# Padded B in two regions cleared once, C rows in sixteen DRAM copies, and x^T issued ahead of the last C rows, in a selective-scan block on one Trainium2 core

## What was changed

Padded B is no longer kept whole in DRAM. bt_d keeps the 32 written places of a row alone. Two regions of one chunk each (band_d) have full rows; they are cleared in the setup, and in the scan each chunk's 32 places are copied into one of them ahead of the loads of dm, which read from there. The clears of the front pass are gone. The front pass also stores the C rows of each chunk in sixteen copies (c_d), and each copy is read by eight partitions. In the scan the C transfers 2 and 3 of a chunk are issued in the chunk's first group, behind x^T, dt and xs, where they were issued in the last group of the chunk before.

```diff
@@ setup @@
+                for e in range(2):
+                    for h in range(2):
+                        sp.dma_start(band_d[e, h, 0:1, :], zeros[0:1, :]).then_inc(s_zero, 16)
+                        sp.dma_start(band_d[e, h, 1:CH + 1, :].rearrange("(s p) n -> p s n", p=P),
+                                     bcast(zeros[:, 0:1], [(0, SUB), (1, BAND)])).then_inc(s_zero, 16)
@@ front @@
-                def clear_b(b, k):
-                    for h in range(2):
-                        sp.dma_start(bt_d[h, b, bass.ds(k * CH + 1, CH), :],
-                                     bass.AP(tensor=bt_d.tensor, offset=0, ap=[(0, CH), (1, BT)])).then_inc(s_btz, 16)
...
-                        clear_b((ch + 1) // NCH, (ch + 1) % NCH)
                         sp.wait_ge(s_xn, ch * SUB + SUB)
                         sp.dma_start(x[:, :, :], t_in["x"][bass.ts(after, CH), :].rearrange("(s p) d -> p s d", p=P))\
                             .then_inc(s_x, 16)
...
                         sp.dma_start(xp_d[b, :, bass.ds(k * CH + 1, CH)], xp[:, :]).then_inc(s_xpo, 16)
+                        sp.dma_start(c_d[:, b, k, :].rearrange("r (n t) -> n r t", t=CH),
+                                     bcast(xp[1 + NS:NX, 0:1], [(0, COPIES), (1, CH)])).then_inc(s_xpo, 16)
@@ scan @@
+                def fill_band(c, b, k):
+                    for h in range(2):
+                        sp.dma_start(band_d[c % 2, h, :, 0:2 * NS], bt_d[h, b, bass.ds(k * CH, CH + 1), :],
+                                     allow_slow_non_contiguous=True).then_inc(s_band, 16)
+
-                def load_b(b, k, i):
+                def load_b(c, i):
                     for r, part in enumerate((0, 1, 0)):
-                        src = bt_d[part, b, bass.ds(k * CH + BLK * EACH * i, BLK + 1), NS:2 * NS]
+                        src = band_d[c % 2, part, bass.ds(BLK * EACH * i, BLK + 1), NS:2 * NS]
...
                 def load_c(b, k, i):
-                    row = xp_d[b, 1 + NS + 4 * i:5 + NS + 4 * i, bass.ds(k * CH + 1, CH)]
-                    sp.dma_start(cc[:, 4 * i:4 * i + 4, :], row.partition_broadcast(P)).then_inc(s_cc[i], 16)
+                    src = c_d[:, b, k, 4 * i * CH:(4 * i + 4) * CH]
+                    sp.dma_start(cc[:, 4 * i:4 * i + 4, :].rearrange("p n t -> p (n t)"),
+                                 bass.AP(tensor=src.tensor, offset=src.offset,
+                                         ap=[tuple(src.ap[0]), (0, P // COPIES), (1, 4 * CH)])).then_inc(s_cc[i], 16)
...
                             load_dt_xs(*at(m + 1))
+                            if m == 0:
+                                if ch > 0:
+                                    for i in range(2, 4):
+                                        sp.wait_ge(s_q, pairs(ch, 4 * i + 4 - NS))
+                                        load_c(b, k, i)
+                                    sp.wait_ge(s_dm[PIECES - 1], 48 * ch)
+                                fill_band(ch + 1, b1, k1)
                             sp.wait_ge(s_n, summed(ch, NS * m))
                             load_w((m + 1) % MD)
                             if m == MD - 2:
+                                sp.wait_ge(s_band, 32 * (ch + 2))
                                 sp.wait_ge(s_dps, ch * STEPS + NBLK * (m + 1) + EACH)
-                                load_b(b1, k1, 0)
+                                load_b(ch + 1, 0)
...
                             if m == MD - 1:
-                                for i in range(2, 4):
-                                    sp.wait_ge(s_q, pairs(ch, NS * m + 4 * i + 4))
-                                    load_c(b1, k1, i)
                                 load_b_ahead(b1, k1)
```

More of the change, by code:

```diff
@@ L22 @@
 ROWS = 3 * (BLK + 1)
-BT = (BLK + 1) * NS
+BAND = (BLK + 1) * NS
+COPIES = 16
 W_DIAG, W_INVT = 0, NS * P
@@ L57, in build @@
         xt_d = nc.dram_tensor("xt_d", [2, BATCH, PAD, DI], F32).ap()
-        bt_d = nc.dram_tensor("bt_d", [2, BATCH + 1, PAD, BT], F32).ap()
+        bt_d = nc.dram_tensor("bt_d", [2, BATCH, PAD, 2 * NS], F32).ap()
+        band_d = nc.dram_tensor("band_d", [2, 2, CH + 1, BAND], F32).ap()
+        c_d = nc.dram_tensor("c_d", [COPIES, BATCH, NCH, NS * CH], F32).ap()
         y_d = nc.dram_tensor("y_d", [BATCH, MD, P, LEN], F32).ap()
@@ L68, in build, with setup @@
             within = sb("within", [P, MD, NS], c=early)
-            setup(nc, sb, sem, t_in, ident, ones, minus_half, margin, within, xs_d, xp_d, xt_d, bt_d, w_d)
-            front(nc, sb, sem, t_in, ident, ones, minus_half, margin, within, clips, xs_d, dt_d, zs_d, xp_d, xt_d, bt_d)
-        scan(nc, sb, sem, ident, clips, xs_d, dt_d, zs_d, xp_d, xt_d, bt_d, w_d, y_d)
+            setup(nc, sb, sem, t_in, ident, ones, minus_half, margin, within, xs_d, xp_d, xt_d, bt_d, band_d, w_d)
+            front(nc, sb, sem, t_in, ident, ones, minus_half, margin, within, clips, xs_d, dt_d, zs_d, xp_d, xt_d, bt_d, c_d)
+        scan(nc, sb, sem, ident, clips, xs_d, dt_d, zs_d, xp_d, xt_d, bt_d, band_d, c_d, w_d, y_d)
         ffn(nc, sb, sem, t_in, ident, minus_half, y_d, out)
-def setup(nc, sb, sem, t_in, ident, ones, minus_half, margin, within, xs_d, xp_d, xt_d, bt_d, w_d):
+def setup(nc, sb, sem, t_in, ident, ones, minus_half, margin, within, xs_d, xp_d, xt_d, bt_d, band_d, w_d):
     with ExitStack() as c:
-        zeros = sb("zeros", [P, 16], c=c)
+        zeros = sb("zeros", [P, BAND], c=c)
         a_log = sb("a_log", [P, MD, NS], c=c)
@@ L103, in _ @@
                                      zeros[:, 0:MD]).then_inc(s_zero, 16)
-                        sp.dma_start(bt_d[h, b, 0:1, :].rearrange("o (p f) -> p (o f)", f=NS),
-                                     zeros[0:BLK + 1, 0:NS]).then_inc(s_zero, 16)
+                        sp.dma_start(bt_d[h, b, 0:1, :], zeros[0:1, 0:2 * NS]).then_inc(s_zero, 16)
+                for e in range(2):
[3 more added lines that the diff above has]
+                                     bcast(zeros[:, 0:1], [(0, SUB), (1, BAND)])).then_inc(s_zero, 16)
                 for m in range(MD):
@@ L110, in _ @@
                     sp.wait_ge(s_wo[i], 16 * MD // 2)
-                sp.wait_ge(s_zero, 16 * 6 * BATCH)
+                sp.wait_ge(s_zero, 16 * (6 * BATCH + 8))
             @block.gpsimd
@@ L165, in _, with front @@
                     dve.sem_inc(s_w, 1)
-def front(nc, sb, sem, t_in, ident, ones, minus_half, margin, within, clips, xs_d, dt_d, zs_d, xp_d, xt_d, bt_d):
+def front(nc, sb, sem, t_in, ident, ones, minus_half, margin, within, clips, xs_d, dt_d, zs_d, xp_d, xt_d, bt_d, c_d):
     HALO = TAPS - 1
@@ L211, in front @@
                                                            S("btl"), S("bto"))
-        s_um, s_btn, s_btz = S("um"), S("btn"), S("btz")
+        s_um, s_btn = S("um"), S("btn")
         s_xto = [S(f"xto{i}") for i in range(SUB)]
@@ L245, in _ @@
                 sp.dma_start(x[:, :, :], t_in["x"][0:CH, :].rearrange("(s p) d -> p s d", p=P)).then_inc(s_x, 16)
-                clear_b(0, 0)
                 with sp.Fori(0, BATCH) as b:
@@ L258, in _ @@
                         sp.dma_start(xp_d[b, :, bass.ds(k * CH + 1, CH)], xp[:, :]).then_inc(s_xpo, 16)
+                        sp.dma_start(c_d[:, b, k, :].rearrange("r (n t) -> n r t", t=CH),
+                                     bcast(xp[1 + NS:NX, 0:1], [(0, COPIES), (1, CH)])).then_inc(s_xpo, 16)
                         for i in range(4, 6):
                             store_turned(ch, b, k, i)
-                        sp.wait_ge(s_btz, ch * 32 + 32)
-                        sp.sem_inc(s_pass, 1)
                         sp.wait_ge(s_btn, ch + 1)
                         for h in range(2):
-                            sp.dma_start(bt_d[h, b, bass.ds(k * CH + 1, CH), 0:2 * NS].rearrange("(s p) n -> p s n", p=P),
+                            sp.dma_start(bt_d[h, b, bass.ds(k * CH + 1, CH), :].rearrange("(s p) n -> p s n", p=P),
                                          bt[:, h, :, :, :].rearrange("p s o n -> p s (o n)").bitcast(F32),
@@ L275, in _ @@
                 sp.wait_ge(s_x, 16 * (BATCH * NCH + 1))
-                sp.wait_ge(s_xpo, BATCH * NCH * 16 + 1)
+                sp.wait_ge(s_xpo, BATCH * NCH * 32 + 1)
                 sp.wait_ge(s_dto, BATCH * NCH * 32 + 1)
                 sp.wait_ge(s_bto, BATCH * NCH * 32 + 1)
-                sp.wait_ge(s_btz, BATCH * NCH * 32 + 32)
                 for i in range(SUB):
@@ L562, in _ @@
                         dve.wait_ge(s_xpm, ch + 1)
-                        dve.wait_ge(s_xpo, ch * 16 + 1)
+                        dve.wait_ge(s_xpo, ch * 32 + 1)
                         dve.tensor_copy(xp[:, :], ps_xp[0:NX, :]).then_inc(s_xpe, 1)
@@ L599, in _, with scan @@
                 dve.wait_ge(s_fl, 3)
-def scan(nc, sb, sem, ident, clips, xs_d, dt_d, zs_d, xp_d, xt_d, bt_d, w_d, y_d):
+def scan(nc, sb, sem, ident, clips, xs_d, dt_d, zs_d, xp_d, xt_d, bt_d, band_d, c_d, w_d, y_d):
     STEPS = MD * NS
@@ L635, in scan @@
```

(19 more changed lines are left out.)

## The program it belongs to

```python
xn = layernorm(x)                            # [2, 4096, 512]
x_ssm, z = split(xn @ W_in.T)                # 1024 channels each
x_ssm = silu(causal_conv4(x_ssm) + conv_b)
xp = x_ssm @ W_xproj.T                       # 33 columns: 1, B (16), C (16)
B_self, C_self = xp[..., 1:17], xp[..., 17:]
dt = softplus(xp @ W_dt.T + b_dt) + 0.001
A = -exp(A_log)                              # [1024, 16]

def step(h, (x_t, dt_t, B_t, C_t)):
    dA = exp(A * dt_t)
    dB = (1 - dA) / (A + 1e-8) * B_t
    h = clip(dA * h + dB * x_t, -10, 10)
    return h, sum_n(C_t * h) + D * x_t

y = scan(step) * silu(z);  x = x + y @ W_out.T
x = x + gated_ffn(layernorm(x))
```

## Baseline

| | |
|---|---|
| three runs, median | 5735.11 us (5722.37 to 5758.62) |
| profiled execution, its own time | 5701.11 us |
| its span | 5699.3 us |
| mean granted TensorE clock | 0.91 |
| busy share of the span, PE / DVE / ACT / POOL | 85 / 68 / 56 / 52% |
| 0 to 1100 us (setup and most of the front pass): PE busy, clock, DMA share | 867.68 us, 0.88, 0.52 |
| 1500 to 4480 us (nearly all scan): PE busy, POOL busy, clock, DMA share | 2638.06 us, 2349.36 us, 0.94, 0.58 |
| 4480 to 5699 us (end of the scan, feed-forward): PE busy, clock, DMA share | 989.89 us, 0.89, 0.25 |

### Profiler output for the unedited kernel

How to read it: one execution, slowest core, us unless ns; L and a number is a source line. 1 busy time by engine, 2 the same in 40 slices (tenths; PEclk the granted TensorE clock), 3 DMA queues, 4 the chain that set the end, 5 groups by cost and what they waited for, 6 DMA issues and landing times. The chain is left out here.

```text
span 5699.3 us, 52848 instructions
## 1 busy us (share of the span) xinstructions
PE 4816.0 (85%) x14838; PEld 2753.1 (48%) x14838; DVE 3895.2 (68%) x4219; ACT 3190.6 (56%) x5654; POOL 2948.4 (52%) x1272
## 2 busy tenths in 40 slices
PE   4878888787578898889888999999889948888888
PEld 3655555565333343334333444444434427666766
DVE  5565655556378898889888988898889934443443
ACT  2553535444467787778777887787778821111100
POOL 1211212111267797778777887888778822222221
PEclk9898888888789999999999999999999979989989
DMA  6454454554546655665566556654665551212121
GB/s 186 145 164 149 153 146 152 165 145 164 162 137 172 172 158 159 173 173 156 160 172 179 161 164 179 179 170 149 179 171 179 159 154 59 74 62 70 61 71 52
DMA packets 610685, 831.02 MB, mean 146 GB/s; under 512 B 112394, under 2 KB 317522, under 8 KB 592467
## 3 DMA queue, kind: packets, MB, share of 16 engines
q1 hardware_dynamic: 565203, 745.22, 45.4%
q10 hardware_dynamic: 45312, 83.90, 3.9%
HBM read 598.35 MB, written 267.39 MB: 152 GB/s over the span
## 5 line engine op out<-in xcount | busy, mean ns | idle before, releaser
L822 POOL TENSOR_TENSOR q<-g,cc 128x1024 f32<-128x1024 f32 x1024 | 2402.1, 2365 | 617.6 <-PE ps_y L905 483.9
L989 DVE TENSOR_TENSOR_SCAN g<-dd,carry,ps_a 128x512 f32<-128x512 f32 x2048 | 2450.5, 1260 | 386.7 <-ACT ps_a L851 246.1
L905 PE MATMUL ps_y<-q,w_s 128*128 128x512 f32 x4104 | 2221.8, 623 | 22.7 <-POOL q L822 9.8
L883 PE MATMUL ps_d<-dm,xk 99*128 99x512 f32 x2064 | 1663.6, 807 | 272.1 <-DMA xk<-xt_d 234.3
L834 ACT ACTIVATE dd<-ps_d 128x512 f32<-128x512 f32 x2064 | 1223.5, 593 | 667.9 <-PE ps_d L883 640.7
L851 ACT ACTIVATE ps_a<-dt_s,small 128x512 f32<-128x512 f32 x2051 | 1415.4, 690 | 0.0
L905 PEld LDWEIGHTS ps_y<-q,w_s 128*128 128x128 f32 x4104 | 743.3, 194 | 866.0 <-issue 451.8
L883 PEld LDWEIGHTS ps_d<-dm,xk 99*128 99x128 f32 x2064 | 399.6, 194 | 816.0 <-issue 759.7
L437 PE MATMUL ps_r_f<-xnt_hi,w_hi 128*128 128x512 f32 x1024 | 423.6, 414 | 181.3 <-ACT zs_f L353 164.7
L437 PE MATMUL ps_r_f<-xnt_hi,w_lo 128*128 128x512 f32 x1024 | 416.2, 406 | 0.0
L437 PE MATMUL ps_r_f<-xnt_lo,w_hi 128*128 128x512 f32 x1024 | 415.3, 406 | 0.0
(11 more groups left out here) (154 smaller groups left out, 5541.8 us busy)
## 6 DMA issues: line engine op xcount, KB each, us to landing
w_s<-w_d SPq DMA_DIRECT2D x129, 1088.0 KB, 5.0
xk<-xt_d SPq DMA_DIRECT2D x777, 132.0 KB
cc<-xp_d SPq DMA_DIRECT2D x68, 1024.0 KB, 14.0
xt_d<-xt_f SPq DMA_DIRECT2D x256, 256.0 KB, 2.2
dm<-bt_d SPq DMA_DIRECT2D x204, 264.0 KB
y_lo<-y_d SPq DMA_DIRECT2D x18, 2048.0 KB, 7.8
bt_d<-bt_d SPq DMA_DIRECT2D x34, 1056.0 KB, 19.6
dt_s<-dt_d SPq DMA_DIRECT2D x129, 256.0 KB, 4.2
```

Source lines behind the costliest of these rows:

```text
L822: pool.tensor_tensor(q[:, s % QB:s % QB + 2, :], g[:, s % GB:s % GB + 2, :], cc[:, n:n + 2, :], ALU.mult).then_inc(s_q, 1)
L883: pe.matmul(ps_d[:, parity, :], xk[:, i // HALF, i % HALF, :], dm[:, i, :, :].rearrange("p t n -> p (t n)"), start=True, stop=True).then_i ...
L905: pe.matmul(ps_y[:, m % 2, :], w[:, m % 2, n * P:(n + 1) * P], q[:, s % QB, :], start=(n == 0), stop=(n == NS - 1)).then_inc(s_n, 1)
L989: dve.tensor_tensor_scan(g[:, s % GB, :], dd[:, m % 2, n, :], ps_a[:, s % AB, :], carry[:, m, n:n + 1], ALU.add, ALU.mult).then_inc(s_g, 1)
```

## On the chip

Faster: a run takes 4.6% less time than it did.

The changed kernel takes 5475.42 us (median of four runs, 5452.17 to 5482.11) against 5732.52 us before: a ratio of 0.9543, 95% interval 0.9504 to 0.9583, so 4.6% faster (257 us between the medians). The profiled execution has a span of 5450.4 us against 5699.3 us.

| stage, us | before | after | difference |
|---|---|---|---|
| setup, to the first load of x | 57.6 | 61.8 | +4.2 |
| front pass, to the first scan matmul | 1487.1 | 1317.5 | -169.6 |
| scan, to the last matmul of ps_d | 3030.0 | 2960.4 | -69.6 |
| the rest (the scan's last few steps, the feed-forward part) | 1124.6 | 1110.7 | -13.9 |

What follows compares the result with a forecast made beforehand. Transfers were taken to hold up both stages once a chunk, with GpSimd's product nearest to a bound in the scan. Front pass -130, scan -210 and costs +12 gave -328 us: 5,735 to 5,407 us, range 5,280 to 5,560.

Steps and rivals of the forecast that it cites:

- Front pass, 8 us a chunk from the removal of the clears ahead of x: Front pass: without the clears ahead of x, TensorE gets back 8 of 10 us a chunk, 130 us in all.
- Scan, x^T ahead of the last two C transfers, 13 of 14.6 us a chunk: Scan, chunk ends: issuing x^T before two C loads saves 13 of TensorE's 14.6 us wait; 210 us with faster C.
- the blocked issue of 22.0 us: Scan, chunk's end: the x^T issue behind two C rows and B's small load was said to be blocked for 22.0 us.
- a little for faster C: Scan: C pieces of 8 KB were to add a little to the x^T saving, within 14 x 15 = 210 us.
- the product 1024 x 2.365 us: Scan: GpSimd's product, given as 2402 us and nearest to a bound, yet with 617.6 us idle.
- Four clears in the setup, 8 us, and B's wait before the first scan matmul, 4 us: Setup and scan start: costs of about 8 us for four 1 MB clears and some 4 us for B, together +12 us.
- The way to the other side: Scan: later x^T and C stall 10 us more a chunk, front pass gains nothing, about 5,900 us; slower 0.03.

## Afterwards

### Why the prediction was right about the time and wrong about the scan

The forecast of 5,407 us was 68 us too fast, with the measured 5,475.42 us inside its range. It put the gain in the wrong stage: 130 us in the front pass and 210 us in the scan were forecast, and 170 and 70 us were measured. That the sum came as near as it did is partly luck: the scan fell short by 140 us, the front pass gave 40 us more, and 13 us came at the end of the scan, where the forecast had no term.

The main cause of the measured outcome is that the load of x no longer stands behind the clears of padded B. With the two clears of 1,056 KB put back ahead of it, the changed kernel took 5649.58 us instead of 5475.42 us. In the kernel before, issuing x ahead of the clears, with nothing else changed, took the time from 5723.83 to 5545.02 us (ratio 0.9707, 0.966 to 0.9755), so it is the clears' place ahead of x that costs and not their volume. VectorE's wait for x fell from 373.5 to 71.1 us there with the clears' whole volume still moved. The Trainium skill, DMA: Bandwidth & Descriptors, section Queues, rings and completion order, states that on each DMA engine the descriptors of a queue are consumed in ring order; by that rule x's reads start behind those of the clears issued ahead of it, and the trace agrees (x landed in 24.0 us behind the clears and in 6.7 to 6.8 us without them ahead).

Point by point:

- **Front pass, 8 us a chunk from the removal of the clears ahead of x: the mechanism right, the term too small.** VectorE's wait for x held up ScalarE's activations and so TensorE, by 10 us a chunk. From one load of x to the next the chunk went from 91.5 to 80.6 us on average, 10.9 us. The forecast held back 2 us for a next bound that isn't there: the front products' idle time fell from 181.3 to 10.5 us. It also left out TensorE's clock. In one chunk of the kernel before, in windows of 8 us:

```profile
core 0: us, PE busy (x) PEld busy (x) DVE busy (x) ACT busy (x) POOL busy (x), PEclk, DMA share, GB/s
...
824.00:832.00 8.00, 7.87 (x35) 6.20 (x33) 0.00 (x0) 0.35 (x1) 0.00 (x0) 1.00 1.01 264
832.00:840.00 8.00, 0.00 (x0) 0.00 (x0) 5.40 (x13) 0.00 (x0) 1.02 (x1) 0.64 0.25 97
840.00:848.00 8.00, 5.65 (x13) 3.98 (x14) 7.79 (x14) 2.58 (x5) 0.00 (x0) 0.51 0.33 131
848.00:856.00 8.00, 7.38 (x28) 2.66 (x26) 5.63 (x9) 3.19 (x6) 0.00 (x0) 1.00 0.31 118
```

  TensorE idles from 832 us on, the granted clock falls, and it is at 0.51, the lower level of 1.2 GHz, while the products resume. These rows are 13 to 45 us behind the issue of the next x (810.67 us). After the change, 16 to 32 us behind the issue of x (876.16 us), it reads as follows.

```profile
892.00:900.00 8.00, 8.00 (x37) 6.64 (x36) 7.75 (x14) 2.63 (x5) 0.00 (x0) 1.00 0.49 194
900.00:908.00 8.00, 8.00 (x34) 4.23 (x33) 0.65 (x2) 0.96 (x2) 0.00 (x0) 1.00 0.00 0
```

  The engine is busy throughout, and the clock stays at 1.00, which is 2.4 GHz. How large the clock's own share is was not measured apart. The front pass also repeats less well than the scan: with x behind the clears it took 1487.1 to 1527.7 us in five profiles, without 1298.4 to 1325.4 us in three. The means of the five and of the three are 196 us apart, while the medians of the whole times put the clears' place at 174 us (put back into the changed kernel) and 179 us (x ahead of them in the kernel before). So the term is some 170 to 200 us, and the 169.6 us of the one pair of profiles lie at its lower end.

- **Scan, x^T ahead of the last two C transfers, 13 of 14.6 us a chunk: this is the step that failed.** The new order alone shortened the scan of the kernel before by 14.8 us, from 3030.0 to 3015.2 us. TensorE's wait for x^T fell by 85.7 us, but GpSimd, which the same forecast called the engine nearest to a bound, then waited 103.7 us for the C that had been moved back, and TensorE waited 59.6 us instead of 9.8 us for GpSimd's products. The forecast priced the wait that the order takes away and put the one that it makes at nothing. In the changed kernel the order even costs: with the C transfers back in their old place the scan took 2945.0 us instead of 2960.4 us, and TensorE's wait for x^T was 132.7 against 132.5 us. The 14.6 us a chunk were also too many: 34.9 of the 234.3 us are one wait at the scan's start, which no order at a chunk's end touches, and the rest is 13.3 us on average for each of the fifteen ends. And the blocked issue of 22.0 us was the longest of the fifteen; their median was 17.5 us. Around a chunk's end the DMA engines are busy at a share near 1, where 4 MB of C go out beside weights, B and x^T. Here the load that was moved ahead pushed the next ones back; after the change TensorE's busy time dips once before the x^T that was moved and again before the following one.

- **Scan, "a little for faster C": the term that was mis-sized, and the one that paid.** With C read in 8 KB pieces instead of 2 KB ones, from sixteen copies and in the old order, the scan was 97.5 us shorter (ratio of the time 0.9854). The bytes loaded were the same, and yet the x^T issue behind them was blocked for 14.5 us instead of 17.5 us (medians of the fifteen ends of a chunk), and TensorE's wait for x^T fell from 234.3 to 132.8 us. With one contiguous copy, also in 8 KB pieces, the scan was 133.9 us shorter, so it isn't the number of copies that pays. Whether it is the length of the pieces or where they start (the 2 KB ones don't start at a multiple of their size) was not separated. The forecast had counted the pieces, 4,096 of 2 KB in two transfers, but gave their number no price. The count was wrong too: 128 partitions times 4 rows are 512 pieces in a transfer and 1,024 in two. So was the product 1024 x 2.365 us, which is 2,422 us; the 2,402 us beside it are GpSimd's busy time, and nothing in the sum rests on it.

- **Four clears in the setup, 8 us, and B's wait before the first scan matmul, 4 us.** The setup took 4.2 us more. From the first issue of the scan's loads to its first matmul it was 8.9 us before and 13.5 us after, 4.6 us more, which is inside the front pass's 169.6 us. What the forecast put at nothing is the band's cost in the scan itself: from the kernel with the sixteen copies alone (2932.5 us) to the changed kernel with the C transfers in their old order (2945.0 us) it was 12.5 us.

- **The way to the other side** was that the stall only moves and grows. It did move, in part: the second dip at the following x^T and GpSimd's new wait of 13.0 us for C are what it described. It didn't grow, and the front pass's gain doesn't depend on it.

- **The end of the scan: a gain without a term.** The kernel before loads two C transfers of 1 MB for a next chunk that never comes, ahead of the store of the last y, whose issue takes 14.39 us behind them. The new order never issues these two, and the store's issue takes 4.17 us. From the last matmul of ps_d to the first load of the feed-forward part it was 39.1 us before, 25.8 us after, and 25.1 us in the kernel before with the new order of C alone. The feed-forward part behind that load takes 1085.5 and 1084.9 us. So of the 13.9 us that the profiles show behind the scan, 13.3 us are the change's. In the kernel before, the new order is worth 14.8 us in the scan and 14.0 us here, which agrees with its whole time (ratio 0.9949, 29 us).

The scan's 69.6 us divide into 97.5 us gained by the C layout, 12.5 us lost by the band and 15.4 us lost by the order. The three are differences of single profiled executions; pairs with the same scan code differed by 2.0 us (3030.0 and 3032.0) and 1.0 us (2960.4 and 2959.4).

### What to carry to other kernels

Look first at which load stands behind a large transfer that isn't needed so soon, and put the load ahead: here two swapped statements were worth 179 us between the medians, more than the scan's three rearrangements together, and needed no byte less. Where the DMA engines are near a share of 1 for tens of microseconds, reordering transfers changes who waits, so price it on the engine that gets the transfer later too. Reading the same bytes from a contiguous layout in longer pieces shortened the stretch itself (C landed in 9.4 us instead of 14.0 us). Look also at what a loop loads ahead for a turn that never comes. Try the plain contiguous layout before spreading a source over copies.

### What the runs showed of the hardware

- A DMA issue isn't free when much is still under way ahead of it: three x^T transfers of 132 KB each kept SyncE for 14.5 to 22.0 us in all behind two 1 MB loads of C in 2 KB pieces and the 4-byte loads of B, for 8.2 to 9.6 us with those two C loads moved behind and in 8 KB pieces, and mostly for 1.17 to 1.25 us in the middle of a chunk. Everything behind it in program order waits too.
- Reading one contiguous row of 8 KB from all 128 partitions was faster than reading sixteen copies of it from eight partitions each: 9.4 against 15.3 us for 1 MB (median from issue to landing), and a scan of 2896.1 against 2932.5 us. In the trace's DMA packets of the scan, one of 8 KB took 309 ns (median) with the one copy and 564 ns with the sixteen. The copies lie 512 KiB apart (2 x 8 x 16 x 512 x 4 bytes). The Trainium skill, DMA: Bandwidth & Descriptors, section Latency and other measured facts, warns of DRAM rows that are a large power of two apart, and states 207 GB/s at 512 KiB against 214 GB/s at full rate. The loss here is far larger than that. No run here separates the distance from the number of sources (a padded distance was not tried), so the cause stays open.
